# Splitting and turning the routed rows before TensorE: a transposing DMA in place of TensorE transposes

## The diff under test

The first two tiles keep the old way. From the third tile on, ScalarE and VectorE split the rows as they were loaded (rows on partitions) into high and low float16 parts in one buffer, and one transposing DMA on the sync queue turns both parts, SBUF to SBUF. TensorE waits for that DMA instead of for VectorE's low part. The split of tile t+3 stands where that of t+2 stood, and the turn of a tile waits until the tile two before it is through `up`. The sync queue issues the turn of t and then the load of t+3.

```diff
-        xhi = [rows[0][:, i, 0:D].bitcast(F16).rearrange("p (k t) -> p k t", k=KD) for i in range(2)]
-        xlo = [rows[0][:, 2 + i, 0:D].bitcast(F16).rearrange("p (k t) -> p k t", k=KD) for i in range(2)]
+        WX = 2 * KD * TP
+        rows16 = rows[0][:].rearrange("p a b -> p (a b)").bitcast(F16)
+        turned = [rows16[:, i * WX:(i + 1) * WX] for i in range(2)]
+        split = [rows16[:, (2 + i) * WX:(3 + i) * WX] for i in range(2)]
+        xhi, xlo = ([b.rearrange("p (j m k t) -> p m k j t", j=2, m=2, k=KD)[:, m] for b in turned] for m in range(2))
+        xhi_rows, xlo_rows = ([b.rearrange("p (j m n) -> p m j n", j=2, m=2)[:, m] for b in split] for m in range(2))
...
             def load_rows(t, s, first=False, size=2):
                 if not first:
-                    sp.wait_ge(xt_done, t - 3)
+                    sp.wait_ge(xlo_ready, t - 3)
                     sp.wait_ge(meta_copied, t - 3)
...
+            def turn_rows(t, s, n=2):
+
+                wait_apart(sp, xlo_ready, t + 1)
+                wait_apart(sp, b_done[1], t - 1)
+                to, rows_of = (b[s][:, 0:n * 2 * D].rearrange("p (b t) -> p b t", t=P) for b in (turned, split))
+                sp.dma_start(to, rows_of, transpose=True).then_inc(x_turned_by_dma[s], 16)
...
             with sp.Fori(1, NSMALL) as o:
                 for k in range(OCT):
-                    load_rows(OCT * o + k, k % 4, size=halves(k))
+                    turn_rows(OCT * o + k, k % 2, halves(k))
+                    load_rows(OCT * o + k + 3, (k + 3) % 4, size=halves(k + 3))
...
-            def x_high(t, s, first, n=2):
-                act.wait_ge(xt_done, t + 1)
-                if not first:
-                    act.wait_ge(b_done[1], t - 1)
-                v.activation(xhi[s][:, :, 0:n * P], tokens(ps_xt[:], KD, n), ACT.Copy, scale=XS).then_inc(xhi_ready, 1)
+            def x_high_rows(t, s, s4, i, turns, n=2):
+                act.wait_ge(xr_loaded[s4], 16 * (i + 1))
+                after(act, x_turned_by_dma[s], 16 * turns)
+                v.activation(xhi_rows[s][:, 0:n, :], xr[s4][:, 0:n, 0:D], ACT.Copy, scale=XS).then_inc(xhi_ready, 1)
...
-            def x_low(t, s, n=2):
+            def x_low_rows(t, s, s4, n=2):
                 dve.wait_ge(xhi_ready, t + 1)
-                v.scalar_tensor_tensor(out=xlo[s][:, :, 0:n * P], in0=tokens(ps_xt[:], KD, n), scalar=XS,
-                                       in1=xhi[s][:, :, 0:n * P], op0=ALU.mult, op1=ALU.subtract).then_inc(xlo_ready, 1)
+                v.scalar_tensor_tensor(out=xlo_rows[s][:, 0:n, :], in0=xr[s4][:, 0:n, 0:D], scalar=XS,
+                                       in1=xhi_rows[s][:, 0:n, :], op0=ALU.mult, op1=ALU.subtract)\
+                    .then_inc(xlo_ready, 1)
...
-            def up(t, s, w, first, n=2):
-                pe.wait_ge(xlo_ready, t + 1)
+            def up(t, s, w, first, n=2, turns=0):
+                if isinstance(turns, int) and turns == 0:
+                    pe.wait_ge(xlo_ready, t + 1)
+                else:
+                    pe.wait_ge(x_turned_by_dma[s], 16 * turns)
...
                 s = k % 2
-                if more:
-                    x_turn(t + 2, (k + 2) % 4, i + (k + 2) // 4, False, n[2])
-                up(t + 1, 1 - s, w_next, False, n[1])
+                up(t + 1, 1 - s, w_next, False, n[1], 2 * i + (k + 1) // 2)
```

More of the change, by code:

```diff
@@ L227, in gat_moe_kernel @@
         odd_i = sb("odd_i", [P, NE], I32)
-        split = sb("split", [P, 1])
+        split_at = sb("split", [P, 1])
         back_by = sb("back_by", [P, NSMALL])
@@ L253, in gat_moe_kernel @@
         xr = [b[:].rearrange("p a b -> p (a b)")[:, 0:2 * ROW].rearrange("p (a n) -> p a n", a=2) for b in x1s + whs]
-        xhi = [rows[0][:, i, 0:D].bitcast(F16).rearrange("p (k t) -> p k t", k=KD) for i in range(2)]
-        xlo = [rows[0][:, 2 + i, 0:D].bitcast(F16).rearrange("p (k t) -> p k t", k=KD) for i in range(2)]
+        WX = 2 * KD * TP
[4 more added lines that the diff above has]
+        xhi_rows, xlo_rows = ([b.rearrange("p (j m n) -> p m j n", j=2, m=2)[:, m] for b in split] for m in range(2))
+        xhi_cols, xlo_cols = ([b.rearrange("p (j m n) -> p m j n", j=2, m=2)[:, m] for b in turned] for m in range(2))
         sil = [xs[0][:, 2 * i:2 * i + 2, :].rearrange("p a b -> p (a b)") for i in range(2)]
@@ L355, in gat_moe_kernel @@
         xt_done = sem("xt_done")
+        x_turned_by_dma = sems("x_turned_by_dma")
         xhi_ready = sem("xhi_ready")
@@ L507, in load_rows @@
                     sp.dma_start(xr[s], disp[bass.ds(r, TP), :].rearrange("(a p) n -> p a n", a=2)).then_inc(xr_loaded[s], 16)
-            for t in range(OCT):
+            def turn_rows(t, s, n=2):
[3 more added lines that the diff above has]
+                sp.dma_start(to, rows_of, transpose=True).then_inc(x_turned_by_dma[s], 16)
+            for t in range(5):
                 load_rows(t, t % 4, t < 4, halves(t))
+            for t in range(2, OCT):
+                turn_rows(t, t % 2, halves(t))
+                load_rows(t + 3, (t + 3) % 4, False, halves(t + 3))
             with sp.Fori(1, NSMALL) as o:
                 for k in range(OCT):
-                    load_rows(OCT * o + k, k % 4, size=halves(k))
[L514 to L518, removed]
+                    turn_rows(OCT * o + k, k % 2, halves(k))
+                    load_rows(OCT * o + k + 3, (k + 3) % 4, size=halves(k + 3))
+            with sp.Fori(MIXED // 4, (NT - 3) // 4) as i:
+                for k in range(4):
+                    turn_rows(4 * i + k, k % 2)
+                    load_rows(4 * i + k + 3, (k + 3) % 4)
+            for t in range(NT - 3, NT):
+                turn_rows(t, t % 2)
         @block.gpsimd
@@ L766, in tokens, with x_high @@
                 return ap.rearrange("p (k t) -> p k t", k=k)[:, :, 0:n * P]
-            def x_high(t, s, first, n=2):
+            def x_high_rows(t, s, s4, i, turns, n=2):
+                act.wait_ge(xr_loaded[s4], 16 * (i + 1))
+                after(act, x_turned_by_dma[s], 16 * turns)
+                v.activation(xhi_rows[s][:, 0:n, :], xr[s4][:, 0:n, 0:D], ACT.Copy, scale=XS).then_inc(xhi_ready, 1)
+            def x_high(t, s):
                 act.wait_ge(xt_done, t + 1)
-                if not first:
-                    act.wait_ge(b_done[1], t - 1)
-                v.activation(xhi[s][:, :, 0:n * P], tokens(ps_xt[:], KD, n), ACT.Copy, scale=XS).then_inc(xhi_ready, 1)
+                v.activation(xhi_cols[s], ps_xt[:].rearrange("p (j n) -> p j n", j=2), ACT.Copy, scale=XS).then_inc(xhi_ready, 1)
             def silu(t, c, first, n=2):
@@ L793, in _, with step @@
             pad_ends(act, range(NE // 2, NE))
-            def step(t, k, first=False, more=True, mixed=False):
+            def step(t, i, k, first=False, more=True, mixed=False):
                 s = k % 2
-                n1, n2 = (halves(k + 1), halves(k + 2)) if mixed else (2, 2)
+                n1, n3 = (halves(k + 1), halves(k + 3)) if mixed else (2, 2)
                 if more:
-                    x_high(t + 2, s, False, n2)
+                    x_high_rows(t + 3, 1 - s, (k + 3) % 4, i + (k + 3) // 4, 2 * i + (k + 1) // 2, n3)
                 silu(t + 1, 0, False, n1)
@@ L805, in step @@
                 h_high(t + 1, 1 - s, 1, first and k == 0, n1)
-            x_high(0, 0, True)
-            x_high(1, 1, True)
+            x_high(0, 0)
+            x_high(1, 1)
+            x_high_rows(2, 0, 2, 0, 0)
             silu(0, 0, True)
@@ L813, in _ @@
             for k in range(OCT):
-                step(k, k, first=True, mixed=True)
+                step(k, 0, k, first=True, mixed=True)
             with act.Fori(1, NSMALL) as o:
                 for k in range(OCT):
-                    step(OCT * o + k, k, mixed=True)
+                    step(OCT * o + k, 2 * o, k, mixed=True)
             with act.Fori(MIXED // UNROLL, (NT - 3) // UNROLL) as i:
                 for k in range(UNROLL):
-                    step(UNROLL * i + k, k)
-            step(NT - 3, 0)
-            step(NT - 2, 1, more=False)
+                    step(UNROLL * i + k, i, k)
+            step(NT - 3, (NT - 3) // UNROLL, 0, more=False)
+            step(NT - 2, (NT - 3) // UNROLL, 1, more=False)
         @block.vector
@@ L1153, in _ @@
             v.tensor_copy(rowi[:, 0:QUICK], rowf[:, 0:QUICK]).then_inc(rows_known, 1)
-            cT.link(v.tensor_scalar(split[:], cum[:, NE - 1:NE], -float(NBIG), 0.0, ALU.add, ALU.max))
-            cT.tick(v.tensor_scalar(back_by[:], twos[:, 1:OCT], split[:, 0:1], None, ALU.min))
-            cT.link(v.scalar_tensor_tensor(out=row_off[:], in0=twos[:, 0:NSMALL], scalar=split[:, 0:1], in1=odds[:, 0:NSMALL],
+            cT.link(v.tensor_scalar(split_at[:], cum[:, NE - 1:NE], -float(NBIG), 0.0, ALU.add, ALU.max))
+            cT.tick(v.tensor_scalar(back_by[:], twos[:, 1:OCT], split_at[:, 0:1], None, ALU.min))
```

(51 more changed lines are left out.)

## The computation

```python
logits = xt @ Wg + bg
top_vals, top_idx = jax.lax.top_k(logits, 2)
top_probs = jax.nn.softmax(top_vals, axis=-1)
gate_w = jnp.zeros((T, E), dtype=xt.dtype).at[jnp.arange(T)[:, None], top_idx].add(top_probs)

def body(y, expert):
    w1, w3, w2, g = expert                      # 256x512, 256x512, 512x256
    h = jax.nn.silu(xt @ w1) * (xt @ w3)
    return (y + g[:, None] * (h @ w2), None)
y, _ = jax.lax.scan(body, jnp.zeros_like(xt), (W1, W3, W2, gate_w.T))
```

## Where the time went without the edit

| | |
|---|---|
| time, median of 3 runs | 911.97 us (907.78 to 917.81) |
| the profiled execution's own time | 915.86 us |
| span of the profile | 914.1 us |
| TensorE busy | 812.3 us (89%) |
| VectorE busy | 611.8 us (67%) |
| ScalarE busy | 370.8 us (41%) |
| GpSimd busy | 502.8 us (55%) |
| TensorE transposes of tiles (L1449) | 270, first at 324.6 us, last at 880.0 us |
| DMA | 105.02 MB, mean 115 GB/s |

### One profiled run, no edit

One profiled execution on the slowest core, in us unless ns is written; L12 is line 12 of the kernel. 1 busy time (PEld: TensorE's weight loads), 2 busy tenths in 40 slices (PEclk: granted clock), 3 DMA queues, 4 the chain that ended last, 5 costly groups with the idle time before them and its releaser, 6 DMA issues.

```text
span 914.1 us, 23195 instructions
## 1 busy us (share of the span) xinstructions
PE 812.3 (89%) x6536; PEld 700.7 (77%) x6537; DVE 611.8 (67%) x1695; ACT 370.8 (41%) x744; POOL 502.8 (55%) x505
## 2 busy tenths in 40 slices
PE   7798888777977179999999999999999999899993
PEld 6576666566755169999999898889889988789982
DVE  4789978898688855666566655666566575466652
ACT  2566646555555133333333333333333243344330
POOL 3224578577686773555555454455455464365554
PEclk9898878797685579999999999999999999999997
DMA  5264565556443652333323313323233233243221
GB/s 159 48 174 156 143 183 186 171 188 182 156 158 109 220 168 77 106 90 97 105 85 101 98 59 94 93 83 101 76 98 92 62 104 95 57 119 105 75 64 58
DMA packets 76846, 105.02 MB, mean 115 GB/s; under 512 B 20206, under 2 KB 59246, under 8 KB 76786
## 3 DMA queue, kind: packets, MB, share of 16 engines
q1 hardware_dynamic: 56434, 52.63, 21.2%
q0 software_dynamic: 19776, 50.63, 16.4%
q10 hardware_dynamic: 576, 1.07, 0.3%
HBM read 61.50 MB, written 46.45 MB: 118 GB/s over the span
## 4 chain that ended last, share of the span: by engine, by line
PE 31%; DMA 27%; issue 16%; DVE 14%; POOL 7%; POOLq 2%; ACT 1%; SPq 1%; DVEq 1%; ACTq 0%
DMA xs<-out_dram,yidx 12%; DMA out_dram<-xs,yidx 6%; PE bank L1462 5%; PE bank L1463 5%; PE bank L1464 5%; PE bank L1357 3%; POOL disp L589 3%; POOL out_dram L651 2%; DMA wst<-in_L_ffn_W_dram 2%; PE bank L1489 2%; PE bank L1490 2%; PE bank L1491 2%; DVE xs L1249 2%; DMA xs<-out_dram,yidx_small 2%; PE bank L1340 1%
## 5 line engine op out<-in xcount | busy, mean ns | idle before, releaser
L1462 PE MATMUL bank<-rows,wall 128*128 128x256 f16 (+1 forms) x1136 | 299.2, 268 | 5.0 <-DVE xs L1233 5.0
L1463 PE MATMUL bank<-rows,wall 128*128 128x256 f16 (+1 forms) x1136 | 299.1, 268 | 0.0
L1464 PE MATMUL bank<-rows,wall 128*128 128x256 f16 (+1 forms) x1136 | 299.1, 268 | 0.0
L651 POOL DMA_INDIRECT out_dram<-xs,yidx x128 | 129.9, 1015 | 154.6 <-DVE xs L1249 133.1
L788 ACT ACTIVATE exh<-xs 128x512 f16<-128x512 f32 (+1 forms) x142 | 86.4, 609 | 310.4 <-DVE xs L1233 310.4
L642 POOL DMA_INDIRECT xs<-out_dram,yidx x128 | 135.3, 1057 | 76.5 <-DMA out_dram<-xs,yidx 39.6
L589 POOL DMA_INDIRECT disp<-rows,idx x128 | 134.0, 1047 | 52.2 <-issue 50.7
L1249 DVE SCALAR_TENSOR_TENSOR xs<-bank,gate,xs 128x256 f32<-128x256 f32 (+1 forms) x142 | 65.9, 469 | 138.1 <-DMA xs<-out_dram,yidx 114.9
L1489 PE MATMUL bank<-wall,exh 128*128 x540 | 147.2, 273 | 0.7 <-DVE uu L1238 0.2
L1490 PE MATMUL bank<-wall,exh 128*128 x540 | 147.2, 273 | 0.0
L1491 PE MATMUL bank<-wall,uu 128*128 x540 | 147.2, 273 | 0.0
(11 more groups left out here) (206 smaller groups left out, 1186.9 us busy)
## 6 DMA issues: line engine op xcount, KB each, us to landing
wst<-in_L_ffn_W_dram SPq DMA_DIRECT2D x24, 512.0 KB
x1s<-disp SPq DMA_DIRECT2D x36, 260.0 KB
xs<-in_x_dram SPq DMA_DIRECT2D x16, 512.0 KB, 5.0
out_dram<-x1s SPq DMA_DIRECT2D x16, 512.0 KB, 5.2
whs<-disp SPq DMA_DIRECT2D x28, 260.0 KB
adjs<-in_adj_dram SPq DMA_DIRECT2D x16, 128.0 KB, 4.7
disp<-rows,idx POOLq DMA_INDIRECT x128, 3.7
xs<-out_dram,yidx POOLq DMA_INDIRECT x128, 2.8
```

Of the source, the lines that this page charges most:

```text
L651: v.indirect_dma_start(out_rows, bass.IndirectOffsetOnAxis(ap=tokens_of(t)[:, j:j + 1], axis=0), yr[t % 2][:, j, :], None, bounds_check=T - 1,
L1462: v.matmul(dst, hi, xh[:, k, :], start=(k == 0), stop=False)
L1463: v.matmul(dst, hi, xl[:, k, :], start=False, stop=False)
L1464: last = v.matmul(dst, lo, xh[:, k, :], start=False, stop=(k == KD - 1))
```

## Expected

The prediction took TensorE to bound the experts: 912 us, less 29 for the dropped transposes, plus 5 for traffic beside the gathers, gives 888 us. It put 8 chances in 10 on 872 to 935 us.

## Measured

Run time went up by 1.6%.

The kernel after takes 927.87 us (median of 4 runs, 923.8 to 930.74), the kernel before beside it 911.54 us; the ratio is 1.016 (95% interval 1.0111 to 1.0209).

The account below looks back on a forecast made before the run.

Parts of the forecast that it names:

- TensorE's work leaves the path: On TensorE, 262 of 270 transposes at 0.11 us each leave the queue, which takes 29 us off the kernel.
- The loop's pace: Loop of gather, add and scatter: the next limit, 6.85 us against a tile of some 7.9 us after the change.
- The price of contention: Turns' traffic beside the gathers: landing 1 us later uses up the loop's slack, mostly around expert changes; 5 us back.
- The rival that the turn lands too late: Turn beyond 10.5 us makes TensorE wait in every tile; at 14 us about 1,000 us; slower by over 1% had 0.22.

## Afterwards

### Why the prediction was wrong

**The main cause.** GpSimd's loop per tile (gather the output rows, VectorE adds, scatter) was as tight as TensorE in the kernel before. TensorE's relief alone is therefore worth little: with three of a tile's four transposes left out and nothing added, the kernel took 904.76 us instead of 909.92, 5 us for 21 us of work, and the loop took 566.7 us instead of 567.7. On top of that the transposing DMA slows the loop: with the turn cut from eight blocks to one and all else kept, the kernel took 908.67 us and the loop 568.4; with the whole turn, 927.87 and 585.8. The prediction took 29 us off and put 5 back; the runs show some 5 off and some 20 put back.

**TensorE's work leaves the path: right in size, wrong in place.** The prediction counted 262 transposes at 0.11 us, 29 us. That much left TensorE's queue. It took TensorE's 99.9% busy share to mean that TensorE sets the pace, and the loop to lie a step behind. But the two shared the path: from 600 to 640 us the chain of waits of the kernel before holds gathers (42.4%), scatters and adds, and no matmul; from 400 to 880 us matmuls hold 35% of it. When results go to two other buffers, so that no gather waits for the last tile's scatter at a change of expert, the change is worth 905.21 - 881.95 = 23.3 us, and TensorE is busy for 97 to 99.9% of the time again from 400 to 800 us. So the arithmetic stood; the limit behind it was missed.

**The loop's pace: the step that failed.** The prediction put the loop at 6.85 us a tile, from one tile, against 7.9 us for TensorE without transposes, and called the difference slack. The mean over all 71 tiles was 567.7 / 71 = 8.0 us, above those 7.9 us. In some eight tiles VectorE came to the add after the rows had landed, so not every tile was the loop's own; yet with TensorE relieved the mean stayed at 8.0. In 19 tiles, mostly at a change of expert, the gather had to wait for a scatter to land, and those took 10.1 us each. Such tiles were named in the prediction, but not counted. Even behind the tile that was read, TensorE had stood for 1.07 us for the late add. Each limit by itself was seen: TensorE's at 905.21 us, in the kernel before with the results sent to other buffers; the loop's at 904.76 us with three of four transposes left out and at 908.67 us with the turn cut to one block. They lie within 4 us of each other.

**The price of contention: 5 us predicted, some 20 us measured.** The prediction had the right mechanism, more DMA traffic beside the gathers and scatters. The size was off: the kernel with the whole turn takes 19 us more than with a turn of one block, 21 us when each is set against the kernel before that ran beside it. Away from changes of expert a tile of the loop takes 7.57 us instead of 7.24. VectorE's longer wait for the gathers (123.6 us from 400 to 880 us, 92.5 before) doesn't show this by itself: with TensorE relieved and no new DMA it was 106.4 us. The same turns added to the kernel before, with nothing waiting for their result, cost 941.96 - 913.2 = 29 us, so the new order of split, turn and `up` isn't needed to explain the loss.

**The rival that the turn lands too late: did not happen.** The prediction's way to slower was a turn of over 10.5 us. In the trace the last packet of a turn ends 2.7 us (median, 4.1 at most) after its issue begins, and TensorE waits hardly at all for anything but the gate product, which stands behind the late add. Slower came by the other road. That 927.87 us lies between the 872 and 935 us of the forecast is luck: the way to slower that it named did not happen, and the one that did was priced at 5 us.

**The form of the DMA.** The same 256 KB a tile as a plain copy in place of the transposing DMA gave 911.16 us, no different from the 909.92 us of the kernel before beside it. The Trainium skill, "Advanced Engine Details and Errata", section "X-Bar Transpose (TRN2)", says that transposing DMAs are as fast as regular ones. The runs here do not agree for this transfer: 1,024 packets of 22 ns against 128 of 87 ns, 1.40 us against 0.69 us of the 16 engines' time, and some 15 us at the end of the kernel. The Trainium skill, "DMA: Bandwidth & Descriptors", section "SDMA does more than copy", gives 256 B as the unit of the transpose; the 256 B packets of the trace agree. Whether the number of packets counts or the transposing itself, and what the packets hold up, the engines' queues or the memory's ports, was not tried.

### What to carry to other kernels

A busy share of 99% does not make an engine the only limit: look for a second loop that goes round once a tile, and take its mean over all tiles with the slow ones in it, not the period of a quiet one. Before work is moved to DMA, ask which chain of transfers runs beside it and has no slack: here 1,024 small packets a tile cost such a chain some 20 us, and the same bytes in 128 packets little. An experiment that leaves the work out without replacing it shows what a change can give at most while the other limit stays: here some 5 us, where 29 were counted.

### What was not expected

With the results sent to other buffers, so that a gather need not wait for the scatter just before it, the kernel before takes 905.21 us; with three of a tile's four transposes left out 904.76 us; with neither, about 912 us. It looks as if the two limits added up. The traces, one of each, say otherwise: from the first gather to the end of the last scatter they take 563.8 us (337.41 to 901.23), 566.7 and 567.7, so the longer limit alone all but gives the time of both. The rest of the difference in these traces lies ahead of the first gather; what makes it was not tried.

That a late add stops TensorE goes by the order of VectorE's queue, where the gate product stands behind it. Whether the gate product ahead of the add would have given the 29 us was not tried.

A transposing DMA that no one waits for cost the kernel before 3.0%, more than the 1.6% of the change itself. Its issue takes 1.27 us of the sync queue, against 0.39 us for a load of 260 KB. Rows of both in the kernel after, timeline of the sync queue:

```profile
611.06 1.28 SPq L520 DMA_TRANSPOSE rows<-rows  x1
615.50 0.39 SPq L513 DMA_DIRECT2D x1s<-disp  x1
```

The granted clock was 0.98 in four of five 80 to 100 us stretches from 400 us on in the kernel after, where TensorE idled, and 1.00 in all of them before. After TensorE had stood for 2.65 us, its matmuls started 0.21 us apart instead of 0.11, which is the lower of the clock's two levels, 1.2 GHz:

```profile
417.62 0.39 PE L1491 MATMUL bank<-rows,wall 128*128 128x256 f16 x1 [2.65 <-DVE xs L1261]
417.80 0.42 PE L1492 MATMUL bank<-rows,wall 128*128 128x256 f16 x1
418.01 0.42 PE L1493 MATMUL bank<-rows,wall 128*128 128x256 f16 x1
```

By an estimate from the 0.98 this took some 7 us of TensorE's pace in all; how much of it reached the end is not known. The kernel before with the turns added that nothing waits for lost more in time, with 0.98 in one of the five.
